# Weights as the stationary operand in a mixture's gate and up products, and token numbers of row blocks from one-hot matmuls

**Trace summary.** The page is one execution under the profiler, slowest core; times in us unless marked ns, Lnnn a source line. Parts: engine busy times, 40 slices in busy tenths (PEclk is TensorE's granted clock), DMA queues, the critical chain, the costliest instruction groups (busy, mean ns, idle before and its releaser), DMA issues.

```text
span 508.4 us, 8968 instructions
## 1 busy us (share of the span) xinstructions
PE 376.7 (74%) x3180; PEld 262.2 (52%) x3180; DVE 331.6 (65%) x776; ACT 206.6 (41%) x476; POOL 251.0 (49%) x230
## 2 busy tenths in 40 slices
PE   1249889999894969310798999999101499798997
PEld 1237667767684656210365666666001267474755
DVE  5989678778676763598632333433179898979541
ACT  5015445444552436310132333333032477866552
POOL 5858696477857192273928212200472755422300
PEclk9989999999998898755698999999755599899999
DMA  7578672654728000142152222110210100000000
GB/s 245 186 238 255 227 215 84 208 176 165 241 85 260 10 23 1 62 129 88 32 195 85 63 63 63 52 46 32 72 44 28 32 11 1 21 1 23 0 23 21
DMA packets 39386, 48.38 MB, mean 95 GB/s; under 512 B 3024, under 2 KB 31568, under 8 KB 39216
## 3 DMA queue, kind: packets, MB, share of 16 engines
q1 hardware_dynamic: 37472, 42.70, 26.4%
q0 software_dynamic: 1872, 5.11, 3.8%
HBM read 34.31 MB, written 13.50 MB: 94 GB/s over the span
## 4 chain that ended last, share of the span: by engine, by line
PE 51%; DVE 26%; DMA 8%; issue 5%; POOL 4%; ACT 4%; SPq 1%; ACTq 0%; DVEq 0%; POOLq 0%
PE act_b L1552 6%; PE dve_b L1906 5%; DVE nmx L1088 4%; PE dve_b L1552 3%; PE turn_b L1552 3%; PE act_b L1607 3%; DVE work L1070 3%; PE act_b L1609 2%; DMA stack_rows<-misc 2%; DMA region<-stack_rows 2%; PE dve_b L1581 2%; PE act_b L1838 2%; PE act_b L1840 2%; PE act_b L1839 2%; PE act_b L1626 2%
## 5 line engine op out<-in xcount | busy, mean ns | idle before, releaser
L1088 DVE TENSOR_REDUCE nmx<-dve_b 128x2 bf16<-128x512 f32 (+1 forms) x96 | 59.8, 678 | 4.1 <-PE dve_b L1582 3.9
L788 ACT ACTIVATE probs<-act_b 128x512 f32<-128x512 f32 x96 | 50.7, 602 | 10.5 <-PE act_b L1611 10.4
L587 POOL TENSOR_TENSOR we<-stage,we 128x1024 f16<-128x1024 f32 x24 | 52.9, 2205 | 2.0
L676 POOL DMA_INDIRECT vcols<-token_rows,index x23 | 23.2, 1010 | 55.3 <-PE turn_b L1804 38.9
L1581 PE MATMUL dve_b<-region 128*128 128x128 f16 (+1 forms) x256 | 37.2, 254 | 15.3 <-DMA region<-stack_rows 11.2
L1357 DVE TENSOR_TENSOR probs<-turn_b,probs 128x512 f16<-128x512 f32 x23 | 15.9, 692 | 38.0 <-ACT probs L894 38.0
L730 POOL TENSOR_TENSOR we<-we 128x512 f32<-128x512 f32 (+1 forms) x18 | 19.3, 1080 | 43.3 <-ACT we L970 43.3
L1609 PE MATMUL act_b<-nmR,pick 128*128 128x256 bf16 (+1 forms) x256 | 38.2, 253 | 0.0
L1607 PE MATMUL act_b<-region 128*128 128x256 f16 (+1 forms) x128 | 37.7, 335 | 0.4 <-ACT probs L788 0.4
L1552 PE MATMUL act_b<-region,we 128*128 128x512 f16 (+1 forms) x180 | 36.0, 348 | 1.7 <-ACT we L970 1.0
L1353 DVE SCALAR_TENSOR_TENSOR probs<-dve_b,probs 128x512 f32<-128x512 f32 x23 | 15.9, 691 | 29.7 <-PE dve_b L1819 29.7
(11 more groups left out here) (261 smaller groups left out, 1038.5 us busy)
## 6 DMA issues: line engine op xcount, KB each, us to landing
stage<-in_weights SPq DMA_DIRECT2D x24, 512.0 KB, 4.9
stack_rows<-misc SPq DMA_DIRECT2D x8, 512.0 KB, 3.1
stack_rows<-misc SPq DMA_DIRECT2D x16, 256.0 KB, 3.4
region<-stack_rows SPq DMA_DIRECT2D x16, 256.0 KB, 3.1
region<-stack_rows SPq DMA_DIRECT2D x32, 128.0 KB, 3.6
stage<-in_weights SPq DMA_DIRECT2D x8, 384.0 KB, 3.9
expert_rows<-probs SPq DMA_DIRECT2D x23, 128.0 KB, 2.3
region<-in_weights SPq DMA_DIRECT2D x1, 1152.0 KB, 5.5
```

The lines of the kernel that those rows point to most:

```text
L587: pool.tensor_tensor(low, s, high, ALU.subtract).then_inc(w_ready, 1)
L788: act.activation(probs[:, k % 6, :], act_b(name)[:], ACT.Exp, scale=SCORE_DOWN).then_inc(act_used.sem, 1)
L1088: dve.tensor_reduce(nmx[h][:, t, h0:h0 + nh], dve_b(name)[:].rearrange("p (h n) -> p h n", h=nh), X, ALU.max, negate=True).then_inc(dve_us ...
```

**Timings so far.**

| what | value |
|---|---|
| time, median of 3 runs | 510.18 us (510.02 to 512.83) |
| the profiled execution's own time | 510.19 us |
| its span in the trace | 508.4 us |
| TensorE (matmuls) busy | 376.7 us, 74% |
| TensorE weight loads busy | 262.2 us, 52% |
| VectorE busy | 331.6 us, 65% |
| GpSimd busy | 251.0 us, 49% |
| ScalarE busy | 206.6 us, 41% |
| mean granted TensorE clock | 0.893 of full speed |
| chain of work that ended last | TensorE 51%, VectorE 26%, DMA 8% of the span |

**Computes.**

```python
def _moe(x_flat, Wr, Wg, Wu, Wd):
    logits = x_flat @ Wr.T
    top_logits, top_idx = jax.lax.top_k(logits, TOP_K)
    probs = jax.nn.softmax(top_logits, axis=-1)
    cw = jnp.zeros((T, NUM_EXPERTS), x_flat.dtype)
    cw = cw.at[jnp.arange(T)[:, None], top_idx].add(probs)
    hg = jnp.einsum('eih,th->eti', Wg, x_flat)
    hu = jnp.einsum('eih,th->eti', Wu, x_flat)
    y = jnp.einsum('ehi,eti->eth', Wd, jax.nn.silu(hg) * hu)
    return jnp.einsum('eth,te->th', y, cw)
```

**Modification.** The gate and up products take a 128x128 piece of the weights as the stationary operand and the turned rows as the moving one, in 48 matmuls of 128 columns for 12 of 512. Their products have hidden numbers on the partitions, so the turn of the hidden rows (`turn_hidden`) is gone, and `hidden_high` and `hidden_low` split what VectorE left in `sgM`. In the routing, `posf` counts from zero within an expert; the row of each pick (`yrowf`) is found first, and the tokens of blocks come from 16 matmuls of `in_rank` (one-hot row within a block, times the token number) with `in_block` (one-hot block), in two parts: blocks 0 to 3, and the rest.

```diff
             def gate_up(bank, name, k, off, reg):
...
                 x = xgT[k % 2]
-                for c in range(DC):
-                    high_w, low_w = (we[s][:, off + c * INTER:][:, bass.ds(reg, INTER)] for s in range(2))
-                    pe.matmul(bank(name)[:], x[:, 0, c, :], high_w, start=(c == 0), stop=False)
-                    pe.matmul(bank(name)[:], x[:, 1, c, :], high_w, start=False, stop=False)
-                    ins = pe.matmul(bank(name)[:], x[:, 0, c, :], low_w, start=False, stop=(c == DC - 1))
+                for o in range(IC):
+                    for c in range(DC):
+                        high_w, low_w = (we[s][:, off + c * INTER + o * P:][:, bass.ds(reg, P)] for s in range(2))
+                        out = bank(name)[:, o * P:(o + 1) * P]
+                        pe.matmul(out, high_w, x[:, 0, c, :], start=(c == 0), stop=False)
+                        pe.matmul(out, high_w, x[:, 1, c, :], start=False, stop=False)
+                        ins = pe.matmul(out, low_w, x[:, 0, c, :], start=False, stop=(c == DC - 1))
                 ins.then_inc(bank.filled.sem, 1)
-
-            def turn_hidden(k):
-                name = f"H{k}"
-                room(turn_b, name)
-                pe.wait_ge(dve_used.sem, dve_used.at(f"U{k}"))
-                for i in range(IC):
-                    ins = pe.transpose(turn_b(name)[:, i * P:(i + 1) * P], sgM[k % 2][:, i * P:(i + 1) * P], ident)
-                ins.then_inc(turn_filled.sem, 1)
...
             for k in range(BLOCKS + 1):
-                if k:
-                    turn_hidden(k - 1)
                 if k < BLOCKS:
                     gate_up(act_b, f"G{k}", k, 0, regs[k])
                     gate_up(dve_b, f"U{k}", k, E0, regs[k])
...
             def hidden_high(k):
-                act.wait_ge(turn_filled.sem, turn_filled.at(f"H{k}"))
+                act.wait_ge(dve_used.sem, dve_used.at(f"U{k}"))
...
-                act.activation(hM[k % 2][:, 0, :], turn_b(f"H{k}")[:], ACT.Copy).then_inc(hid_high.sem, 1)
+                act.activation(hM[k % 2][:, 0, :], sgM[k % 2], ACT.Copy).then_inc(hid_high.sem, 1)
...
-                dve.tensor_tensor(hM[k % 2][:, 1, :], turn_b(f"H{k}")[:], hM[k % 2][:, 0, :], ALU.subtract).then_inc(turn_used.sem, 1)
+                dve.tensor_tensor(hM[k % 2][:, 1, :], sgM[k % 2], hM[k % 2][:, 0, :], ALU.subtract).then_inc(hid_low.sem, 1)
...
                 p_ = posf[:, b].rearrange("p k t -> p (k t)")
-                done(dve.tensor_tensor(reach[:], p_.unsqueeze(2).broadcast_to([P, 2 * TT, QUOTA + 1]),
-                                       col(COL_Q128, QUOTA + 1).unsqueeze(1).broadcast_to([P, 2 * TT, QUOTA + 1]), ALU.is_ge))
-                wait()
-                done(dve.tensor_reduce(group[:], reach[:, :, 0:QUOTA], X, ALU.add))
-                done(dve.tensor_tensor(in_group[:], reach[:, :, 0:QUOTA], reach[:, :, 1:QUOTA + 1], ALU.subtract))
+                done(dve.tensor_tensor(passed[:], p_.unsqueeze(2).broadcast_to([P, 2 * TT, EXPERT_BLOCKS - 1]),
+                                       col(COL_K128 + 1, EXPERT_BLOCKS - 1).unsqueeze(1).broadcast_to([P, 2 * TT, EXPERT_BLOCKS - 1]), ALU.is_ge))
+                wait()
+                done(dve.tensor_reduce(group[:], passed[:], X, ALU.add))
...
+            def blocks_of(part):
+
+                k0, k1 = INDEX_GROUPS[part]
+                n = k1 - k0 + 1
+                done(dve.tensor_tensor(reach[:, :, k0:k1 + 1], yrowf[:].unsqueeze(2).broadcast_to([P, PICKS, n]),
+                                       col(COL_K128 + k0, n).unsqueeze(1).broadcast_to([P, PICKS, n]), ALU.is_ge))
+                wait()
+                dve.tensor_tensor(in_block[:, :, k0:k1], reach[:, :, k0:k1], reach[:, :, k0 + 1:k1 + 1], ALU.subtract).then_inc(rows_placed, 1)
+
+            def tokens_of(part):
+
+                k0, k1 = INDEX_GROUPS[part]
+                name = f"ix{part}"
                 dve.wait_ge(dve_filled.sem, dve_filled.at(name))
...
+                dve.tensor_copy(index[:, k0:k1], dve_b(name)[:, 0:k1 - k0]).then_inc(dve_used.sem, 1)
...
+                done(dve.tensor_tensor(base_e[:], ends[:], nblk[:], ALU.subtract))
+                wait()
+                done(dve.tensor_tensor(picked, hots[:].rearrange("p b k t e -> p (b k t) e"), base_e[:].unsqueeze(1).broadcast_to([P, PICKS, EXPERTS]), ALU.mult))
+                wait()
+                done(dve.tensor_reduce(shift[:], picked, X, ALU.add))
+                wait()
+                done(dve.scalar_tensor_tensor(yrowf[:], shift[:], float(P), posf[:].rearrange("p b k t -> p (b k t)"), ALU.mult, ALU.add))
+                wait()
+                blocks_of(0)
...
-                for k0, k1 in INDEX_GROUPS:
-                    n = k1 - k0
-                    done(dve.tensor_tensor(of_block[:, k0:k1], blk[:, 2, k0:k1].unsqueeze(2).broadcast_to([P, n, QUOTA]),
-                                           col(COL_Q128, QUOTA).unsqueeze(1).broadcast_to([P, n, QUOTA]), ALU.is_equal))
...
-                    done(dve.tensor_tensor(of_block[:, k0:k1], of_block[:, k0:k1], tokens[:].unsqueeze(1).broadcast_to([P, n, QUOTA]), ALU.mult))
-                    wait()
-                    done(dve.tensor_reduce(indexf[:, k0:k1], of_block[:, k0:k1], X, ALU.add))
-                    wait()
-                    dve.tensor_copy(index[:, k0:k1], indexf[:, k0:k1]).then_inc(index_ready, 1)
-
-            def result_rows():
...
+                dve.tensor_copy(offset[:], expert_col[:]).then_inc(blocks_ready, 1)
+                tokens_of(0)
+                blocks_of(1)
+                dve.tensor_copy(yrow[:].rearrange("p b k t -> p (b k t)"), yrowf[:]).then_inc(yrow_ready, 1)
+                tokens_of(1)
...
             turned(0)
             turned(1)
-            result_rows()
             weights_of(LAST)
...
-            def row_tokens(w):
-
-                name = f"ix{w}"
+            def row_tokens(part):
+
+                name = f"ix{part}"
+                k0, k1 = INDEX_GROUPS[part]
                 room(dve_b, name)
-                pe.wait_ge(places_ready.sem, places_ready.at(w))
-                for i in range(2 * TT):
-                    ins = pe.matmul(dve_b(name)[:, 0:QUOTA], in_rank[:, i, :], in_group[:, i, :], start=(i == 0), stop=(i == 2 * TT - 1))
+                pe.wait_ge(rows_placed, 1 + part)
+                for i in range(PICKS):
+                    ins = pe.matmul(dve_b(name)[:, 0:k1 - k0], in_rank[:, i, :], in_block[:, i, k0:k1], start=(i == 0), stop=(i == PICKS - 1))
                 ins.then_inc(dve_filled.sem, 1)
...
-            sp.wait_ge(turn_filled.sem, turn_filled.at(f"ot{INST - 1}1"))
+            sp.wait_ge(dve_used.sem, dve_used.at("ix1"))
             for b in batches:
                 sp.dma_start(vT[b][:], ctxT_d[b:b + 1].rearrange("o (c p) t -> p (o c) t", p=P)).then_inc(v_loaded, 16)
```

More of the change, by code:

```diff
@@ L69 @@
 BLOCKS = 2 * NTOK // P + EXPERTS - 1
-QUOTA = EXPERTS * NTOK // P
+EXPERT_BLOCKS = NTOK // P
+PICKS = 2 * BATCH * TT
 INDEX_GROUPS = [(0, 4), (4, BLOCKS)]
 C_ID, C_TRIQ, C_TRIK, C_COL = 0, P, 2 * P, 3 * P
-COL_LN1, COL_W, COL_U, COL_IOTA, COL_HALF, COL_REST, COL_TOKEN, COL_FIRST, COL_K, COL_K128, COL_J128 = 0, 2, 4, 6, 14, 18, 19, 27, 35, 58, 81
-COL_Q128 = 89
-N_COL = COL_Q128 + QUOTA + 1
+COL_LN1, COL_W, COL_U, COL_IOTA, COL_HALF, COL_REST, COL_TOKEN, COL_K = 0, 2, 4, 6, 14, 18, 19, 27
+COL_K128 = COL_K + BLOCKS
+N_COL = COL_K128 + BLOCKS + 1
 C_ROW = C_COL + N_COL
@@ L132, in ring_events @@
             dve += [f"wo{w}0", f"wo{w}1"]
-        if v is not None:
-            dve.append(f"ix{v}")
         if second:
@@ L155, in ring_events @@
     act += [f"p{LAST}.{k}" for k in range(6)] + [f"o{LAST}0"] + [f"p{LAST}.{k}" for k in range(6, 12)] + [f"o{LAST}1", f"x2{w}", f"x2{LAST}"]
-    dve += [f"rk{w - 1}", f"wo{w}0", f"wo{w}1", f"ix{w - 1}", f"wo{LAST}0", f"wo{LAST}1", f"lg{w}", f"rk{w}", f"lg{LAST}", f"ix{w}", f"rk{LAST}", f"ix{LAST}"]
+    dve += [f"rk{w - 1}", f"wo{w}0", f"wo{w}1", f"wo{LAST}0", f"wo{LAST}1", f"lg{w}", f"rk{w}", f"lg{LAST}", f"rk{LAST}", "ix0", "ix1"]
     for k in range(BLOCKS + 1):
@@ L160, in ring_events @@
             dve.append(f"U{k}")
-        if k:
-            turn.append(f"H{k - 1}")
         if k + 2 < BLOCKS:
@@ L249, in kernel_body @@
         xw, att, r2 = (work[:, i] for i in range(3))
-        of_block = work[:].rearrange("p k t n -> p (k t n)")[:, 0:BLOCKS * QUOTA].rearrange("p (k n) -> p k n", k=BLOCKS)
+        table = work[:].rearrange("p k t n -> p (k t n)")
+        reach = table[:, 0:PICKS * (BLOCKS + 1)].rearrange("p (i k) -> p i k", i=PICKS)
+        in_block = table[:, 400:400 + PICKS * BLOCKS // 2].bitcast(F16).rearrange("p (i k) -> p i k", i=PICKS)
+        picked = table[:, 600:600 + PICKS * EXPERTS].rearrange("p (i e) -> p i e", i=PICKS)
         qbd = [[region[:, (2 * i + h) * 2048:(2 * i + h + 1) * 2048].rearrange("p (h a n) -> p h a n", h=4, a=2) for h in range(2)] for i in range(2)]
@@ L279, in kernel_body @@
```

(101 more changed lines are left out.)

9 lines of the change are left out of this document (removed).

**Estimate beforehand.** TensorE, busy 43.89 of 44.00 us, was taken to pace the block loop. Savings of 7.5 us ahead of the seventh gather's wait and 7.9 behind it, less 0.8, gave 14.6 us: 496 us, between 490 and 504.

**Effect.** New time over old: 1.0395, so slower.

The changed kernel takes 531.05 us (median of 4 runs, 529.22 to 531.91) for 510.1 us, a ratio of 1.0395 (worked out from the single executions, not from the medians) with a 95% interval of 1.0349 to 1.0441: slower by 4%. Its profiled execution spans 530.1 us for 508.4.

A forecast was written before the change was run, and what follows sets the result against it.

The forecast's parts named there:

- The pace of the short products: Gates and ups in the block loop: 48 products of 128 columns at 0.055 us, about 2.64 us, no more than before.
- The strongest way to slower: Block loop: register-addressed weight loads keep 128-column products at 0.10 us, kernel some 540 us; slower by over 1% given 0.15.
- The turns of the hidden rows: Block loop on TensorE: taking out the four turns, 0.44 us, saves 0.4 us per block.
- The front: Ahead of the first block's result: shorter routing (3 us), no hidden-row wait (2.26 us), less slow clock; result about 7.5 us sooner.
- The wait for the seventh gather: Block loop: the next weights' load, 6.01 us, delays this gather; the wait moves forward with the first result, sparing the gain.
- The split and gather on GpSimd every 4.5 us: Between blocks: GpSimd's work repeats every 4.5 us, above the new block's 4.1, costing perhaps 0.8 us.

**Why the prediction was wrong.**

The main cause of the loss is register arithmetic in TensorE's own instruction stream: instructions that work out, in registers, where the next weights lie. Each chunk of three products needs two weight addresses that depend on the block's expert, and each pair of addresses two register instructions ahead of its matmuls. Cutting 512 columns into 128 made 32 such instructions out of 8 per block in gates and ups. In the changed kernel a chunk takes 0.24 us where its products need 0.166, and a block 6.02 us. With the weights of gates and ups at fixed addresses, and nothing else changed, a block takes 4.22 us and the kernel 497.0 us; the change as made takes 531.05. With the rows stationary again and only the products cut to 128 columns, the loss is there as well: blocks of 6.17 us.

- **The pace of the short products** was the step that failed. The prediction read 0.055 us for a product of 128 columns with its own weight load from the four turns of gathered rows, set 48 x 0.055 = 2.64 us for gates and ups, no more than before, and so expected a block 0.4 us shorter. The register instructions that the cut multiplies it put at nothing, without a reason. The size is right for the array: with fixed addresses 48 products took 2.68 us. But the four turns have fixed addresses and no register instruction between them, so the row could not price what stood between the 48 products. In the changed kernel these took about 3.7 us (311.21 to 314.88), and a block went from 4.56 to 6.02 us.
- **A second price came with it.** The prediction left out the reading of the next block's offset into a register. Before, and with fixed addresses in the changed kernel, it stayed hidden behind TensorE's lead, that is the work already issued that its array has still to do. With the lead used up, it shows as an idle gap ahead of the turn; with all offsets read before the loop a block fell from 6.02 to 5.37 us, which puts it at 0.65 us per block and the arithmetic at 1.16. The arithmetic is the main one, as the reading costs nothing where the lead is kept.
- **The strongest way to slower** named "a weight load with an address from a register" and 540 us. The direction and nearly the time were right, the mechanism wrong, so the nearness was luck: with the low weights left out, so that a chunk has one address for two, all 48 loads still took it from a register, at about 0.056 us each (498.6 us), and with every block on the first block's offset, its addresses worked out once, blocks were of 4.21 us too (497.6 us).
- **The turns of the hidden rows** give back 0.34 us a block for the 0.4 forecast: 4.22 us with fixed addresses for 4.56 before. The total of the prediction, 496 us, is near what that kernel takes (497.0), though its terms came out smaller: besides the 0.34 us a block, the first result came 6.5 us sooner and not 7.5.
- **The front**: 3 us were estimated for the routing, 3.8 were won to the first gather. The first result came 5.2 us sooner, not 7.5: the second gather took longer, beside the recurrence's loads, and the arithmetic slowed the second block already (12.0 us from the second turn to the first result, for 10.4 with fixed addresses). The routing alone made the kernel 503.5 us, a gain of 1.6%.
- **The wait for the seventh gather**, as forecast, moved forward with the first result where the loop was fast (2.81 us of it with fixed addresses). In the slow loop the gather arrived in time.
- **The split and gather on GpSimd every 4.5 us**, put at 0.8 us, cost little: beside the seventh gather the loop waited for the sixth alone, 0.20 us with fixed addresses and 0.78 us with every block on the first block's offset.

How instructions and array run side by side can be read in the trace: the first three chunks of a block run at the array's pace and the later ones do not, so the lead gained during the down products (whose chunks of 256 columns keep the array busy for 0.33 us each) is used up there. The trace has the register instructions too, the fused ones (several sums in one), the single ones and the reading of the offset (line, count, least, middle and longest time in ns, first and last start in us):

```profile
L1796 PEldq FUSED_REGOPS  x368: 42/46/51, 239.6 to 374.8; - x184
L1798 PEldq ALU_OP  x368: 32/32/42, 239.7 to 375.0; - x184
L1817 PEldq TENSOR_LOAD <-offset x23: 297/301/492, 233.6 to 369.1; - x23
L1817 PEldq FUSED_REGOPS  x23: 151/151/165, 234.1 to 369.5; - x23
```

From the fourth chunk of a block on, in each of the blocks behind the second, the first weight load of a chunk starts 0.095 us after the fused instruction that works out its address, and the third load 0.060 us after the single one (once 0.071): 0.155 of a chunk's 0.24 us. In the block whose products start at 317.19 the first loads of the first three chunks start 0.19, 0.18 and 0.11 us after theirs, so the lead can be seen running out. That is the arithmetic itself in the slow chunks, and not a longer program that has to be loaded. The Trainium skill's page "Advanced Engine Details and Errata", section "Sequencer Loop", says that the sequencer pushes engine instructions into a queue and executes control instructions itself; a lead that shrinks by what control instructions cost agrees with that, with 0.24 for 0.166 us per chunk. It also has other engine instructions read and queued while a control instruction runs; the trace does not show that here, as the turn of the gathered rows, which needs no address from a register, starts its weight load only 0.72 us after the reading of the offset (L1817) starts.

The Trainium skill's page "TensorE: Matmul & The Clock Gate", section "Wait — 56ns, not 53.3ns?", gives 55.6 ns from start to start for 128 columns at the full clock. The trace agrees, at 0.055 us, with fixed addresses and in the first three chunks of a block of the changed kernel; it departs behind them, with about 0.08 us a product.

Not settled is where between 24 and 40 register instructions a block the loss begins, and how long a lead TensorE can build up; no run measured either.

**What to carry to other kernels.**

Before cutting a product into smaller ones, count the instructions between them in the engine's own stream, above all register instructions for addresses that are only known at run time: they are not in any busy time, and here 24 in a block of 4.21 us cost nothing while 40 made it 5.37 us. A row gives the price of a short matmul only with the same instructions around it. The signature in a profile is an engine below full busy time, at full clock, whose idle time is put down to "issue", after a few products at full pace.

**What the hardware showed that was not expected.**

- A read of one 32-bit offset from on-chip memory into a TensorE register holds the stream for about 0.65 us (23 reads in a row: 15.00 us idle). The load itself has 0.30 us of that (L1817 above), and the next register instruction starts 0.36 us after the load's start. The Trainium skill's page "DMA: Bandwidth & Descriptors", section "Latency and other measured facts", gives a floor of about 600 ns for `tensor_load`; the whole reading is near it, the load alone lies below.
- Going from 40 to 24 register instructions per block won as much as going to none of them in the loop: blocks of 4.21 us both times.
- 1 MB of loads came 8 us later (the recurrence's values, issued at 226.08 before and 234.19 after), beside the first gathers. In the chain of waits, the gather that the second turn waited for took 5.15 us, for 2.90 before, and 4.03 to 4.76 us in five other runs with the changed routing. No run moved the loads alone, so that they are the cause is likely but not shown.
